# Comparison against a row of column numbers held in PSUM, and relu on ScalarE with the row sum on GpSimd in the collecting stage

## The chip, the cores and the metric

The kernel runs on one core of one Trainium2 chip (trn2). The metric is the device time of one execution in microseconds. Three runs of the kernel before gave 3946.91, 3949.83 and 3951.83 us; the median is 3949.83 us. The engines are called by the profile's names: PE (TensorE, matmul; PEld is its weight load), DVE (VectorE), ACT (ScalarE), POOL (GpSimd) and SP (SyncE, which issues DMAs).

## The reference

Four graph layers over 50000 nodes of 128 features run one after the other, each added to its input and layer-normalised. The edges are sorted by their destination, and every layer sums, for each node, rows that its incoming edges gather. Cut to what matters:

```python
# layer 0 (gin)
agg = segment_sum(h[src], dst, N);  z = relu(((1 + eps) * h + agg) @ W1 + b1) @ W2 + b2
x = layernorm(x + relu(layernorm(z + h) * gamma + beta))
# layer 1 (two graph convolutions, hidden width 256), layer 2 (one propagation)
conv(x, W, b) = segment_sum((x @ W)[src] * norm, dst, N) + b          # with self loops
x = layernorm(x + relu(conv(relu(conv(x, W1, b1)), W2, b2)))
x = layernorm(x + relu(0.9 * propagate(x) + 0.1 * x))
# layer 3
msg = alphas[rels] * (x @ w_rel[rels])[src]                            # one row for each edge
vrps = zeros.at[dst].add(msg).at[dst].add((x @ update)[dst])           # count(dst) * x @ update
x = layernorm(x + relu(vrps))
```

## The kernel before

The 50000 rows are cut into 98 groups of 4 tiles of 128 rows. The program is a chain of stages with a barrier between them, and each stage sweeps over the 98 groups: ten steps are written out, then a loop whose body holds eight steps, then the tail. The stages are gin (layer 0), gcn (the first convolution), gcn2 (the second, in the profile also named gcn_), appnp (layer 2), msg (the messages of layer 3) and col (the collecting stage, which sums the messages and makes the output).

In all stages but msg a group's segment sum is a product on PE. DVE compares, for each of the group's 4 tiles and 2 (sometimes 3) windows of edges, the destination of each edge (`dst_win`) with the column numbers 0 to 127 (`iota_row`): 128 x 1024 elements in one instruction (L453), and 128 x 512 more for the 13 groups of 98 with a third window. The result `sel` is a matrix of ones and zeros, by which PE multiplies the edges' rows (L415). DVE may run ahead by as many groups as there are `sel` buffers: two in gcn, four elsewhere.

In gin, gcn, gcn2, appnp and msg the edges' rows come by indirect DMAs: POOL issues four for each group (L385, 128 rows each), and every second group copies 8 columns of row numbers first (L379). They land in a ring of eight groups, and POOL waits there for PE to have read the old rows.

In gcn2 and appnp (`propagate`) the order on DVE within a step is: `rd` (L1192 or L1195), the first mix of `u` (L1203 or L1205, 128 x 512), the statistics (L468), `nm` (L1215), their merging (L474), the second mix with relu (L1223, 128 x 512), L478, the comparison L453, and the reciprocal L482.

In col SP loads two tables by plain DMAs: the rows of x into `xin` and the messages into `ring`. POOL multiplies x by the count of incoming edges (`xc`, L1571). PE transposes that (L1586), ACT copies the transpose out of PSUM (L1631), and PE adds its product by `update` (L419) to the window sums (L415). DVE takes the relu of the sums and adds x (L1651, `mix`), and makes the statistics (L468), the negated mean times scale `nm` (L1663), the merging L474, L478 and L482. ACT takes the root (L1625) and normalises (L1620, four instructions), and issues the store. The stages' lags are written in L1548; each engine works through its own list in order, and semaphores alone join them.

Of the kernel before, what the change touches and what calls it, by code (L numbers as in the profile page):

```python
# [7 lines left out]
ALU = mybir.AluOpType  # L8
ACT = mybir.ActivationFunctionType
# [13 lines left out]
def build(nc, x, src, dst, ea1, ea2, etype, eps, W1, b1, W2, b2, gamma, beta,  # L23
# [42 lines left out]
    with ExitStack() as whole:  # L66
# [382 lines left out]
        def build_sel(dve, q, sel, done):  # L449


            def compare(first, n):
                return nc.vector.tensor_tensor(  # L453
                    sel[:, first:first + n, :],
                    dst_win[:, bass.ds(q * (G * WIN) + first, n)].unsqueeze(2).to_broadcast([P, n, P]),
                    iota_row[:].unsqueeze(1).to_broadcast([P, n, P]), ALU.is_equal)
            compare(0, G * (WIN - 1))
            first = win_off[0:1, bass.ds(q, 1), 0:1].rearrange("p g w -> p (g w)")
            with dve.If(dve.value_load(first, min_val=0, max_val=2 * RING * G - 1) > RING * G - 1):  # L459
                compare(G * (WIN - 1), G).then_inc(done, 1)  # L460
            with dve.Else():
                nc.vector.memset(sel[:, G * WIN - 1, 0:1], 0.0).then_inc(done, 1)
# [432 lines left out]
        def gcn_hidden():  # L895
          with ExitStack() as ctx:
# [18 lines left out]
            aTp, hTp, zp = ps("aTp", [P, G * P]), ps("hTp", [P, H2, G * P]), ps("zp", [P, G, D])  # L915
            (idx_in, turn, sel_ready, sums_ready, own_ready, a_ready, aT_turned, aT_ready, h_done, hT_ready, z_done,
# [113 lines left out]
            @block.vector  # L1030
            def _(dve):
                def step(s, m, on):
                    if on(SEL):
                        q, b = s - SEL, (m - SEL) % 2
                        if on(SEL + 2):
                            dve.wait_ge(sums_ready, q - 1)
                        build_sel(dve, q, sel[b], sel_ready)
                    if on(TURN):
                        q, b = s - TURN, (m - TURN) % 2
                        dve.wait_ge(sums_ready, q + 1)  # L1040
                        dve.wait_ge(own_ready, G * (q + 1))
# [15 lines left out]
        def propagate(pre, from_t, res_t, to_t, keep):  # L1057
          bias_form = keep is None
          with ExitStack() as ctx:
# [24 lines left out]
            sums = [ps(f"sums{i}", [P, G, D]) for i in range(2)]  # L1084
            (idx_in, turn, sel_ready, sums_ready, xr_ready, v_ready, mix, stat, rs_ready, nm_ready, y_ready,
# [94 lines left out]
            def _(dve):  # L1180
                nc.vector.tensor_scalar(dscale[:], dinv[:], 1.0 if bias_form else keep, None,
# [3 lines left out]
                def step(s, m, on):  # L1185
# [332 lines left out]
        def collect():  # L1518
          with ExitStack() as ctx:
# [44 lines left out]
            def _(pool):  # L1564
# [9 lines left out]
                sweep(step, COUNT)(pool)  # L1574

            @block.tensor
            def _(pe):
                kept = []
                def step(s, m, on):
# [8 lines left out]
                    if on(SUM):  # L1588
# [8 lines left out]
                        if on(SUM + 2):  # L1597
                            pe.wait_ge(mix, q - 1)
# [5 lines left out]
            def _(act):  # L1604
                def step(s, m, on):
# [20 lines left out]
                    if on(TURN):  # L1626
# [4 lines left out]
                        nc.scalar.copy(xT[b][:], xTp[b][:].rearrange("p t d -> p (t d)")).then_inc(xT_ready, 1)  # L1631
                sweep(step, STORE)(act)
# [5 lines left out]
            def _(dve):  # L1638
                def step(s, m, on):
                    if on(SEL):  # L1640
# [3 lines left out]
                        build_sel(dve, q, sel[(m - SEL) % 4], sel_ready)  # L1644
# [58 lines left out]
```

## Time and profile before

| | us |
|---|---|
| median of three runs | 3949.83 |
| the profiled execution | 3938.41 |
| its span | 3936.7 |
| PE busy | 3174.5 (81%) |
| DVE busy | 2787.0 (71%) |
| POOL busy | 2700.8 (69%) |
| ACT busy | 2422.0 (62%) |

The profile is of one execution. Its own time is 11.4 us under the median of the runs, 0.3%. The shares of the table are means over stages with different limits, so each stage has to be read by itself: which engine has work left all the time, and what the others wait for. The page cuts the span into 40 slices of 98.4 us; the gathering stages gcn, gcn2 and appnp lie in slices 9 to 27, col in the last four.

### The profile page before, as it was taken

What the parts mean: (1) busy time and instruction counts of PE and PEld (TensorE: products, weight loads), DVE (VectorE), ACT (ScalarE), POOL (GpSimd) and SP (SyncE); (2) the same over time, 40 slices, a digit from 0 to 9 for tenths busy, and PEclk for the clock granted to TensorE, in tenths of its full rate; (3) what the DMA queues carried; (4) which work ended last, traced back from release to release, by engine and by line L of the source; (5) the groups of instructions that cost most, each with busy time, mean ns of one, the idle gap of its engine ahead of it and who ended that gap; (6) DMA issues with size and microseconds to landing.
All of it is one profiled execution on the core that took longest, in us unless ns stands there. A gap on an engine that the chain in (4) does not pass through costs nothing. (4 is left out here: it accounts for less than half of the span.)

```text
span 3936.7 us, 95019 instructions
## 1 busy us (share of the span) xinstructions
PE 3174.5 (81%) x19081; PEld 2506.1 (64%) x19082; DVE 2787.0 (71%) x10005; ACT 2422.0 (62%) x7362; POOL 2700.8 (69%) x2512
## 2 busy tenths in 40 slices
PE   0988888867999995666674766667999999978887
PEld 0877777756888884666674666663444444448887
DVE  3799899883434343776774776675888888869998
ACT  0566666665666664766774767674666666645555
POOL 3888777617777754777766787767888888842322
PEclk9999999988999997888887888788999999989999
DMA  2233333324444435666654555442222222236765
GB/s 54 79 106 107 102 102 104 97 69 127 133 133 132 134 105 140 195 183 185 196 152 115 140 140 143 137 115 65 64 64 63 63 62 64 63 94 179 202 196 149
DMA packets 741313, 467.81 MB, mean 119 GB/s; under 512 B 53347, under 2 KB 709518, under 8 KB 741102
## 3 DMA queue, kind: packets, MB, share of 16 engines
q1 hardware_dynamic: 419246, 207.71, 18.7%
q0 software_dynamic: 63296, 129.40, 13.0%
q10 hardware_dynamic: 258560, 128.39, 11.4%
q8 instruction: 71, 1.16, 0.1%
q14 instruction: 140, 1.15, 0.1%
HBM read 311.03 MB, written 154.25 MB: 118 GB/s over the span
## 5 line engine op out<-in xcount | busy, mean ns | idle before, releaser
L415 PE MATMUL gcn_sums<-gcn_ring,gcn_sel 128*128 x3344 | 533.1, 304 | 248.9 <-DMA gcn_ring<-yz_t,gcn_idx 73.8
L1394 PE MATMUL msg_rel<-msg_relw,msg_xsT 128*128 128x512 f32 x1568 | 724.7, 606 | 7.3 <-DVE msg_odd L1494 1.7
L415 PEld LDWEIGHTS gcn_sums<-gcn_ring,gcn_sel 128*128 128x128 f32 x3344 | 477.9, 213 | 269.7 <-issue 266.2
L1439 ACT ACTIVATE msg_parts<-msg_rel,msg_coef 128x128 f32<-128x128 f32 x1568 | 446.9, 368 | 297.9 <-PE msg_rel L1394 297.9
L1394 PEld LDWEIGHTS msg_rel<-msg_relw,msg_xsT 128*128 128x128 f32 x1568 | 282.4, 190 | 373.3 <-issue 235.5
L453 DVE TENSOR_TENSOR gcn_sel<-dst_win,iota_row 128x1024 f32<-128x1024 f32 (+1 forms) x222 | 255.1, 1159 | 341.3 <-PE gcn_sums L415 327.6
L415 PE MATMUL appnp_sums<-appnp_ring,appnp_sel 128*128 x1672 | 322.7, 327 | 207.7 <-DMA appnp_ring<-y_t,appnp_idx 83.3
L385 POOL DMA_INDIRECT msg_xs<-x_t,msg_sidx x352 | 398.9, 1133 | 94.6 <-issue 94.5
L385 POOL DMA_INDIRECT gin_ring<-in_x,gin_idx x352 | 380.7, 1081 | 109.7 <-issue 92.5
L385 POOL DMA_INDIRECT appnp_ring<-y_t,appnp_idx x352 | 376.2, 1069 | 101.1 <-issue 89.8
L385 POOL DMA_INDIRECT gcn_ring<-y_t,gcn_idx x352 | 367.8, 1045 | 106.3 <-issue 102.0
L385 POOL DMA_INDIRECT gcn_ring<-yz_t,gcn_idx x352 | 370.9, 1054 | 101.1 <-issue 92.6
L415 PEld LDWEIGHTS appnp_sums<-appnp_ring,appnp_sel 128*128 128x128 f32 x1672 | 277.2, 232 | 226.9 <-issue 224.8
L1571 POOL TENSOR_TENSOR col_xc<-col_xin,cnt 128x512 f32<-128x512 f32 x98 | 113.2, 1155 | 289.0 <-PE col_xTp L1586 273.2
L415 PE MATMUL col_sums<-col_ring,col_sel 128*128 x1672 | 272.7, 289 | 42.6 <-issue 35.2
L415 PEld LDWEIGHTS col_sums<-col_ring,col_sel 128*128 128x128 f32 x1672 | 232.8, 200 | 55.1 <-issue 53.0
L1620 ACT ACTIVATE col_yo<-col_u,col_nm,col_rs 128x128 f32<-128x128 f32 x392 | 161.5, 482 | 161.7 <-DVE col_nm L1663 161.2
L1342 POOL TENSOR_TENSOR msg_parts<-msg_parts 128x1024 f32<-128x1024 f32 x98 | 231.7, 2364 | 28.6 <-ACT msg_parts L1439 26.9
L415 PE MATMUL gin_sums<-gin_ring,gin_sel 128*128 x1672 | 210.8, 280 | 43.5 <-DMA gin_ring<-in_x,src_idx 32.9
L1490 DVE TENSOR_SCALAR msg_even<-msg_rel,msg_coef 128x128 f32<-128x128 f32 x392 | 133.6, 341 | 151.6 <-PE msg_rel L1394 151.6
L415 PEld LDWEIGHTS gin_sums<-gin_ring,gin_sel 128*128 128x128 f32 x1672 | 200.1, 193 | 46.9 <-issue 45.6
L709 PE MATMUL gin_zTp<-ident,gin_agg 128*128 128x128 f32 x784 | 167.1, 296 | 75.1 <-ACT gin_agg L793 74.5
(223 smaller groups left out, 8355.3 us busy)
## 6 DMA issues: line engine op xcount, KB each, us to landing
y_t<-gin_yo ACTq DMA_DIRECT2D x98, 256.0 KB
gcn_yin<-y_t SPq DMA_DIRECT2D x98, 256.0 KB, 3.1
yz_t<-gcn_yo ACTq DMA_DIRECT2D x98, 256.0 KB, 2.4
gcn_yin<-yz_t SPq DMA_DIRECT2D x98, 256.0 KB, 3.4
gcn_rin<-y_t SPq DMA_DIRECT2D x98, 256.0 KB, 4.2
y_t<-gcn_yo ACTq DMA_DIRECT2D x98, 256.0 KB
appnp_yin<-y_t SPq DMA_DIRECT2D x98, 256.0 KB, 3.0
x_t<-appnp_yo ACTq DMA_DIRECT2D x98, 256.0 KB
```

The lines of the kernel that those rows point to most:

```text
L385: nc.gpsimd.indirect_dma_start(out=tabs[0][:, m * G + t, 0:D], out_offset=None, in_=tabs[1][:, :], in_offset=bass.IndirectOffsetOnAxis(ap= ...
L415: ins = nc.tensor.matmul(sums[t], sel[:, i * G + t, :], rows[:, bass.ds(((where[t] + i) & last) * (D + 1), sums[t].shape[-1])], start=(i = ...
L453: return nc.vector.tensor_tensor(sel[:, first:first + n, :], dst_win[:, bass.ds(q * (G * WIN) + first, n)].unsqueeze(2).to_broadcast([P, n ...
L709: nc.tensor.matmul(to, agg[b][:, t, 0:D], ident[:], start=True, stop=False)
L1342: nc.gpsimd.tensor_tensor(half, half, parts[w][:, 2:4, :, :], ALU.add).then_inc(rested, 1)
L1394: ins = nc.tensor.matmul(rel[t % 2][:, h * B // 2:(h + 1) * B // 2, :].rearrange("p b d -> p (b d)"), xsT[:, c, t * P:(t + 1) * P], relw[: ...
L1439: nc.scalar.activation(parts[c][:, i - DV, t, :], rel[t % 2][:, i, :], ACT.Copy, scale=coef[:, c, t, i:i + 1]).then_inc(scaled, 1)
L1490: ins = nc.vector.tensor_scalar(to, rel[t % 2][:, i, :], coef[:, c, t, i:i + 1], None, ALU.mult)
L1571: nc.gpsimd.tensor_tensor(xc[b][:], xin[:, slot, :, :], cnt[:, bass.ds(q * G, G)].unsqueeze(2).to_broadcast([P, G, D]), ALU.mult).then_inc ...
L1620: nc.scalar.activation(yo[b][:, t, :], u[c][:, t, :], ACT.Identity, bias=nm[b][:, t:t + 1], scale=rs[c][:, t:t + 1]).then_inc(y_ready, 1)
```

## The change

1. In gcn, gcn2, appnp and col DVE first copies `iota_row` into a PSUM tensor `line` (128 x 128), and `build_sel` reads the column numbers from there. The destinations are still read from SBUF, and `sel` is still written to SBUF. gin keeps `iota_row`.
2. In col the instruction L1651 of DVE is replaced by two: ACT takes the relu of `sums` out of PSUM into the new SBUF buffer `rl` (two of them), and POOL adds `rl` and `xin` into `u`. A step RELU is put in at lag 3, so all later steps of a group come one step later; PE now waits for the relu where it waited for the mix.

```diff
-        def build_sel(dve, q, sel, done):
+        def build_sel(dve, q, sel, done, line=iota_row):
...
-                    iota_row[:].unsqueeze(1).to_broadcast([P, n, P]), ALU.is_equal)
+                    line[:].unsqueeze(1).to_broadcast([P, n, P]), ALU.is_equal)
...
+            line, line_ready = ps("line", [P, P]), sem("gcn_line_ready")
...
+                nc.vector.tensor_copy(line[:], iota_row[:]).then_inc(line_ready, 1)
+                dve.wait_ge(line_ready, 1)
...
-                        build_sel(dve, q, sel[b], sel_ready)
+                        build_sel(dve, q, sel[b], sel_ready, line)
...
-            COUNT, SEL, TURN, SUM, MIX, STAT, ROOT, SHIFT, NORM, STORE = 0, 1, 1, 2, 3, 4, 5, 6, 7, 8
+            COUNT, SEL, TURN, SUM, RELU, MIX, STAT, ROOT, SHIFT, NORM, STORE = 0, 1, 1, 2, 3, 4, 5, 6, 7, 8, 9
...
+                    if on(MIX):
+                        q, b, slot = s - MIX, (m - MIX) % 2, (m - MIX) % RING
+                        pool.wait_ge(rl_ready, q + 1)
+                        if on(MIX + 4):
+                            pool.wait_ge(y_ready, G * (q - 3))
+                        nc.gpsimd.tensor_tensor(u[(m - MIX) % 4][:], rl[b][:], xin[:, slot, :, :],
+                                                ALU.add).then_inc(mix, 1)
...
-                            pe.wait_ge(mix, q - 1)
+                            pe.wait_ge(rl_ready, q - 1)
...
+                    if on(RELU):
+                        q, b = s - RELU, (m - RELU) % 2
+                        act.wait_ge(sums_ready, q + 1)
+                        if on(RELU + 2):
+                            act.wait_ge(mix, q - 1)
+                        nc.scalar.activation(rl[b][:], sums[b][:], ACT.Relu).then_inc(rl_ready, 1)
...
-                    if on(MIX):
-                        q, b, slot = s - MIX, (m - MIX) % 2, (m - MIX) % RING
-                        dve.wait_ge(sums_ready, q + 1)
-                        dve.wait_ge(x_in[slot], nth(q, slot, RING))
-                        if on(MIX + 4):
-                            dve.wait_ge(y_ready, G * (q - 3))
-                        nc.vector.scalar_tensor_tensor(out=u[(m - MIX) % 4][:], in0=sums[b][:], scalar=0.0, in1=xin[:, slot, :, :],
-                                                       op0=ALU.max, op1=ALU.add).then_inc(mix, 1)
```

How the instructions stand now. DVE, one step of the loop of col, before:

```order
L453 TENSOR_TENSOR col_sel<-dst_win,iota_row 128x1024
L459 ISA
L459 TENSOR_LOAD win_off
L459 ISA x2
L459 COMPARE_AND_BRANCH
L453 ISA
L453 TENSOR_TENSOR col_sel<-dst_win,iota_row 128x512
L459 UNCONDITIONAL_BRANCH
L462 MEMSET col_sel 128x1
L461 UNCONDITIONAL_BRANCH
L1651 SCALAR_TENSOR_TENSOR col_u<-col_sums,col_xin 128x512
L468 BN_STATS col_st<-col_u 128x6 x4
```

and after, DVE at the same place, where `nm` has become line 1680:

```order
L453 TENSOR_TENSOR col_sel<-dst_win,col_line 128x1024
L459 ISA
L459 TENSOR_LOAD win_off
L459 ISA x2
L459 COMPARE_AND_BRANCH
L453 ISA
L453 TENSOR_TENSOR col_sel<-dst_win,col_line 128x512
L459 UNCONDITIONAL_BRANCH
L462 MEMSET col_sel 128x1
L461 UNCONDITIONAL_BRANCH
L468 BN_STATS col_st<-col_u 128x6 x4
L1679 REGISTER_ALU
```

The mix is gone from between the comparison and the statistics, and the comparison reads `col_line` in the place of `iota_row`. POOL, the loop of col, before (its only work there is `xc`):

```order
L1571 TENSOR_TENSOR col_xc<-col_xin,cnt 128x512
L1571 ISA
L1571 TENSOR_TENSOR col_xc<-col_xin,cnt 128x512
L1571 ISA
L1571 TENSOR_TENSOR col_xc<-col_xin,cnt 128x512
```

and after, POOL at the same place:

```order
L1580 TENSOR_TENSOR col_xc<-col_xin,cnt 128x512
L1587 ISA
L1588 TENSOR_TENSOR col_u<-col_rl,col_xin 128x512
L1580 ISA
L1580 TENSOR_TENSOR col_xc<-col_xin,cnt 128x512
L1587 ISA
L1588 TENSOR_TENSOR col_u<-col_rl,col_xin 128x512
```

Each `xc` is now followed by the sum of a group four steps older. ACT, one step of that loop, after:

```order
L1629 DMA out<-col_yo 128x4x128
L1636 ACTIVATE col_yo<-col_u,col_nm,col_rs 128x128 x4
L1640 REGISTER_ALU
L1641 ACTIVATE col_rs<-col_rv 128x4
L1644 REGISTER_ALU
L1647 COPY col_xT<-col_xTp 128x512
L1653 ACTIVATE col_rl<-col_sums 128x512
```

The relu (L1653) is new and stands last in ACT's step.

## Rows read from the trace of the kernel before

**Rows 1.** Stretches (gcn, gcn2, in col): us, busy (count) by engine, PEclk, DMA share, GB/s.
```profile
882.00:1480.00 598.00, 566.57 (x3901) 472.46 (x3902) 234.84 (x580) 389.50 (x1039) 440.24 (x437) 0.98 0.47 127
1480.00:2070.00 590.00, 392.39 (x2581) 372.24 (x2579) 391.53 (x1560) 393.69 (x1297) 425.19 (x437) 0.82 0.62 176
...
3600.00:3900.00 300.00, 266.37 (x2172) 257.35 (x2171) 283.75 (x1051) 168.47 (x453) 88.32 (x76) 0.95 0.68 196
```

**Rows 2.** Groups by line, POOL: count, busy us, mean ns, idle before.
```profile
L385 POOL DMA_INDIRECT appnp_ring<-y_t,appnp_idx x352 | 376.2, 1069 | 101.1 <-issue 89.8 <-POOL appnp_idx L379 6.9 <-PE appnp_sums L419 4.3
L385 POOL DMA_INDIRECT gcn_ring<-yz_t,gcn_idx x352 | 370.9, 1054 | 101.1 <-issue 92.6 <-POOL gcn_idx L379 7.0 <-PE gcn_sums L419 1.5
...
L379 POOL COPY appnp_idx<-src_idx 128x8 int32 x44 | 18.4, 418 | 0.2
```

**Rows 3.** Timeline of gcn, DVE and POOL: start us, duration us, idle before.
```profile
1099.91 1.13 DVE L1045 SCALAR_TENSOR_TENSOR gcn_a<-gcn_sums,dinv,gcn_own 128x128 f32<-128x128 f32 x4
...
1104.48 1.23 DVE L453 TENSOR_TENSOR gcn_sel<-dst_win,iota_row 128x1024 f32<-128x1024 f32 x1 [3.44 <-PE gcn_sums L415]
...
1104.92 1.61 POOL L385 DMA_INDIRECT gcn_ring<-y_t,gcn_idx  x1 [0.30 <-issue]
```

**Rows 4.** Timeline of POOL, first and last gather that a comparison delays.
```profile
1538.31 1.50 POOL L385 DMA_INDIRECT gcn_ring<-yz_t,src_idx  x1 [0.30 <-issue]
...
2619.76 1.54 POOL L385 DMA_INDIRECT appnp_ring<-y_t,appnp_idx  x1 [0.30 <-issue]
```

**Rows 5.** Timeline of gcn2: two gathers of POOL, and the first mix on DVE.
```profile
1671.18 1.52 POOL L385 DMA_INDIRECT gcn_ring<-yz_t,gcn_idx  x1 [0.31 <-issue]
...
1672.10 0.69 DVE L1203 TENSOR_TENSOR gcn_u<-gcn_v,cb2r 128x512 f32<-128x512 f32 x1
...
1673.01 0.94 POOL L385 DMA_INDIRECT gcn_ring<-yz_t,gcn_idx  x1 [0.30 <-issue]
```

**Rows 6.** Groups by line in col, 3600 to 3900 us.
```profile
L415 PE MATMUL col_sums<-col_ring,col_sel 128*128 x1266 | 206.6, 289 | 33.6 <-issue 29.7 <-DVE col_u L1651 1.9 <-ACT col_xT L1631 1.8
...
L1651 DVE SCALAR_TENSOR_TENSOR col_u<-col_sums,col_xin 128x512 f32<-128x512 f32 x75 | 51.6, 689 | 3.0 <-PE col_sums L419 2.4
```

**Rows 7.** Single lines over the program: ns min/median/max, then first and last start.
```profile
L1663 DVE SCALAR_TENSOR_TENSOR col_nm<-col_mv,col_rs x98: 136/146/1022, 3543.1 to 3927.7; 128x4 f32<-128x4 f32 x98
...
L478 DVE TENSOR_SCALAR col_rv<-col_mv x98: 169/170/1001, 3536.2 to 3926.1; 128x4 f32<-128x4 f32 x98
...
L692 POOL TENSOR_TENSOR gin_xb<-gin_xin,b2r x98: 1262/1277/1779, 106.2 to 828.9; 128x512 f32<-128x512 f32 x98
...
L1571 POOL TENSOR_TENSOR col_xc<-col_xin,cnt x98: 1038/1039/2123, 3519.0 to 3905.8; 128x512 f32<-128x512 f32 x98
...
L1651 DVE SCALAR_TENSOR_TENSOR col_u<-col_sums,col_xin x98: 676/690/693, 3531.1 to 3922.2; 128x512 f32<-128x512 f32 x98
...
L1205 DVE SCALAR_TENSOR_TENSOR appnp_u<-appnp_xr,appnp_v x98: 679/692/766, 2112.1 to 2654.8; 128x512 f32<-128x512 f32 x98
```

**Rows 8.** Timeline in col, from one comparison to the next.
```profile
3706.93 1.65 ACT L1620 ACTIVATE col_yo<-col_u,col_nm,col_rs 128x128 f32<-128x128 f32 x4 [1.07 <-DVE col_nm L1663]
...
3707.78 1.23 DVE L453 TENSOR_TENSOR col_sel<-dst_win,iota_row 128x1024 f32<-128x1024 f32 x1
...
3708.58 0.56 ACT L1631 COPY col_xT<-col_xTp 128x512 f32<-128x512 f32 x1
...
3708.94 0.69 DVE L1651 SCALAR_TENSOR_TENSOR col_u<-col_sums,col_xin 128x512 f32<-128x512 f32 x1
...
3709.55 0.86 DVE L468 BATCH_NORM_STATS2 col_st<-col_u 128x6 f32<-128x128 f32 x4
...
3710.33 0.14 DVE L1663 SCALAR_TENSOR_TENSOR col_nm<-col_mv,col_rs 128x4 f32<-128x4 f32 x1
...
3710.98 0.17 DVE L478 TENSOR_SCALAR col_rv<-col_mv 128x4 f32<-128x4 f32 x1
...
3711.32 1.23 DVE L453 TENSOR_TENSOR col_sel<-dst_win,iota_row 128x1024 f32<-128x1024 f32 x1
```

More of the change, by code:

```diff
@@ L1084, in propagate @@
             sums = [ps(f"sums{i}", [P, G, D]) for i in range(2)]
+            line, line_ready = ps("line", [P, P]), sem(pre + "line_ready")
             (idx_in, turn, sel_ready, sums_ready, xr_ready, v_ready, mix, stat, rs_ready, nm_ready, y_ready,
@@ L1180, in _ @@
             def _(dve):
+                nc.vector.tensor_copy(line[:], iota_row[:]).then_inc(line_ready, 1)
+                dve.wait_ge(line_ready, 1)
                 nc.vector.tensor_scalar(dscale[:], dinv[:], 1.0 if bias_form else keep, None,
@@ L1231, in step @@
                             dve.wait_ge(sums_ready, q - 3)
-                        build_sel(dve, q, sel[(m - SEL) % 4], sel_ready)
+                        build_sel(dve, q, sel[(m - SEL) % 4], sel_ready, line)
                     if on(STAT):
@@ L1534, in collect @@
             yo = [sb(f"yo{i}", [P, G, D]) for i in range(2)]
+            rl = [sb(f"rl{i}", [P, G, D]) for i in range(2)]
             st = [sb(f"st{i}", [P, G, 6]) for i in range(2)]
@@ L1538, in collect @@
             sums, xTp = ([ps(f"{n}{i}", [P, G, D]) for i in range(2)] for n in ("sums", "xTp"))
+            line, line_ready = ps("line", [P, P]), sem("col_line_ready")
             (sel_ready, sums_ready, xc_ready, x_turned, xT_ready, mix, stat, rs_ready, nm_ready, y_ready,
@@ L1545, in collect @@
             y_out = [sem(f"col_y_out{i}") for i in range(2)]
-            passed = sem("col_dve_passed")
+            passed, rl_ready = sem("col_dve_passed"), sem("col_rl_ready")
             block = open_block()
-            COUNT, SEL, TURN, SUM, MIX, STAT, ROOT, SHIFT, NORM, STORE = 0, 1, 1, 2, 3, 4, 5, 6, 7, 8
+            COUNT, SEL, TURN, SUM, RELU, MIX, STAT, ROOT, SHIFT, NORM, STORE = 0, 1, 1, 2, 3, 4, 5, 6, 7, 8, 9
             LATE = SUM - LAG_HI
@@ L1573, in step @@
                                                 ALU.mult).then_inc(xc_ready, 1)
-                sweep(step, COUNT)(pool)
+                    if on(MIX):
[5 more added lines that the diff above has]
+                                                ALU.add).then_inc(mix, 1)
+                sweep(step, MIX)(pool)
             @block.tensor
@@ L1638, in _ @@
             def _(dve):
+                nc.vector.tensor_copy(line[:], iota_row[:]).then_inc(line_ready, 1)
+                dve.wait_ge(line_ready, 1)
                 def step(s, m, on):
@@ L1643, in step @@
                             dve.wait_ge(sums_ready, q - 3)
-                        build_sel(dve, q, sel[(m - SEL) % 4], sel_ready)
-                    if on(MIX):
-                        q, b, slot = s - MIX, (m - MIX) % 2, (m - MIX) % RING
-                        dve.wait_ge(sums_ready, q + 1)
-                        dve.wait_ge(x_in[slot], nth(q, slot, RING))
-                        if on(MIX + 4):
-                            dve.wait_ge(y_ready, G * (q - 3))
-                        nc.vector.scalar_tensor_tensor(out=u[(m - MIX) % 4][:], in0=sums[b][:], scalar=0.0, in1=xin[:, slot, :, :],
-                                                       op0=ALU.max, op1=ALU.add).then_inc(mix, 1)
+                        build_sel(dve, q, sel[(m - SEL) % 4], sel_ready, line)
                     if on(STAT):
```

## The prediction

> **What bounds the kernel now.** I read the busy time by stretch first, to see which engine has work all the time in which stage. In gcn PE is busy 566.57 of 598 us; it waits for little but the first gathers. In gcn2 no engine is near that: PE 392, DVE 392, ACT 394, POOL 425 of 590 [rows 1]. The groups by line say why: POOL's idle time before a gather of gcn2 is 101.1 us over 352 gathers, 92.6 of it "issue", so 0.29 us before each, and only 1.5 us of it is for PE. Busy plus issue, 1.054 + 0.29 us times four a group, is 5.4 us, which with the copies is nearly the whole 5.6 us of a group. POOL never rests there, so gcn2 and appnp go at the pace of its gathers [rows 2]. In the 300 us inside col DVE is busy 283.75, 95%, PE 266.37 and POOL 88 [rows 1]; 75 groups pass, 4.00 us each [rows 6]. DVE bounds col, with PE close behind.
>
> Next I looked at what a gather costs. Undelayed it takes 0.94 us [rows 5]; the means are 1.054 and 1.069 [rows 2]. The timeline shows the difference: the comparison of gcn runs from 1104.48 to 1105.71, the gather that starts inside it at 1104.92 takes 1.61 us and ends 0.82 us after the comparison does. So the gather stood still until the comparison was over. DVE's L1045, which has its first operand in PSUM and one tensor in SBUF, delays none: 74 gathers of gcn start during it and take 0.949 us in the mean; the row at 1099.91 is one run of it [rows 3]. What delays POOL is a DVE instruction with both tensors in SBUF. It works the other way too: `nm` in col (two SBUF inputs, 0.146 us in the median) reaches 1.02 us, and L478 reaches 1.00 us, against 0.17; in each of these cases POOL's `xc` was running. The mix L1651, PSUM and SBUF, never goes over 0.693 us, though 21 of its 98 runs started during an `xc` [rows 7].
>
> **Comparison from PSUM, gathering stages.** I went through the gathers of gcn2 and appnp against DVE's instructions. A comparison delays 33 gathers in each, 66 in all, from 1538.31 to 2619.76 us; the mean excess over 0.94 us is 0.67 us (the first 0.56, the last 0.60), together 44 us [rows 4]. The short copies of row numbers are delayed too: their mean in appnp is 0.418 us where 0.20 is undelayed; the comparisons' part is 5.2 us there and 2.6 in gcn2, 8 us [rows 2]. That is 52 us that goes if the comparison frees the way as L1045 does. The other DVE instructions with two SBUF tensors stay: L1203 or L1205 and L1223, two each group. Some of the gain is given back to them. The row shows it: the gather at 1671.18, delayed to 1.52 us, is followed by one at 1673.01 that takes 0.94, because the mix L1203 (1672.10 to 1672.79) was over by then. Without the delay the next gather would have started at 1672.43, inside the mix, and stood 0.36 us [rows 5]. I take this for half of the 85 delays (66 gathers, 19 copies), with 0.30 us each: 13 us. Net 39 us. The upper bound is 52, nothing given back. The lower is 20: every delay meets another (85 x 0.30 = 26 back), and POOL, now ahead, waits a further 5 us for the ring.
>
> The Trainium skill (SBUF — State Buffer, section Who interferes with whom) says that an instruction of VectorE with two SBUF inputs contends with GpSimd instructions that read SBUF, and that descriptor generation should escape it because it needs the write side (marked there as inferred). The gather at 1104.92 [rows 3] speaks against that last part. By the rule the delays have another cause and this term is 0; that is a rival below.
>
> In gcn the same delays cost POOL more, but PE is busy throughout, and the comparison there waits for PE, not PE for it. I take 1 us, for the first groups; bounds 0 and 4. The copy of `iota_row` at a stage's start is a short instruction while PE waits for the first gathers: 0.
>
> The comparison's own time with an operand in PSUM is not in the trace. The nearest rows are L1651 with PSUM (0.690 us) and L1205 without (0.692), both 128 x 512 [rows 7]: 0 more. From the other side, L1045's four instructions of 128 x 128 take 1.13 us [rows 3], 0.28 each with overlap; I allow up to 0.05 us more a comparison and take 0.05. It lies under other work everywhere but in col, where it is in the sum. The Trainium skill (VectorE: DVE Perf Modes, The TRN2 errata) gives a fixed 120 cycles with a PSUM source against 58, which at 0.96 GHz would be 0.065 us, or 6 us over col; the two medians do not show it.
>
> **Collecting stage.** DVE's step without stalls is 3.54 us from one comparison to the next (3707.78 to 3711.32). The mix takes 0.61 of it (3708.94 to 3709.55) [rows 8]. That leaves 2.93, with the PSUM read 2.98. To that come 0.08 for third windows (13 of 98, 0.61 each), as now. The comparison is no longer held up by `xc`, but `nm` and L478 still are, and POOL now works 1.04 (`xc`) + 1.28 (the sum, priced by L692, also 128 x 512 with two SBUF tensors) = 2.32 us a group instead of 1.04 [rows 7]. ACT gets a relu of 0.56 us, as the copy at 3708.58 [rows 8]; ACT is busy 168 of 300 us, 2.25 a group, and goes to 2.8: hidden. The sums on PE wait for the relu, which is ready earlier than the mix was.
>
> What the stalls come to I work out by following one loop. Call T the end of `nm`. ACT normalises from T+0.07 for 1.65 us [rows 8], POOL's sum needs that buffer and runs T+1.80 to T+3.07, and `xc` of the next step is queued behind it (0.1 us later, 1.04 us). The next `nm` would come at T+2.83: it stands for the sum until 3.07 and ends at 3.22; now `xc` runs 3.22 to 4.27, and L478, due 0.50 after `nm` at 3.72, stands until 4.27. The step after that is late by this, so its `nm` (due 6.60) finds the next `xc` (6.39 to 7.43) and ends at 7.58. Then L478 is free and it begins again. So the steps alternate between 3.22 and 4.36 us, 3.79 in the mean, of which 0.81 is stalls. Now 44 runs of `nm`, 9 of L478 and 15 comparisons that meet `xc` lose 29 us together, 0.30 a group, and 3.54 + 0.08 + 0.30 is 3.92 of the 4.00 measured. With the 0.08 left over and the 0.08 for third windows the new step is 3.95. Gain: 0.05 x 98 = 5 us.
>
> The bounds. Below: if the phases fall well, PE is next. Its busy time is 266.37/75 = 3.55 us a group, with all its "issue" idle (29.7) it is 3.95 [rows 1, 6]; a part of that idle is waiting for DVE that the view cannot name, so I take the middle, 3.75: a gain of 25 us. Above: the 4.36 step every time, which with 0.16 is 4.52: 0.52 x 98 = 51 us lost.
>
> **Sum.** -39 (gcn2, appnp) - 1 (gcn) - 5 (col) = -45 us. The profiled execution took 3938.4 us, of which the span is 3936.7: 3893. It lies 11.4 us under the median of the runs, 3949.8, with which the changed kernel is compared: 3905 us.
>
> **Rivals.**
> 1. Everything frees: 52 us in the gathers, 25 in col, 1 in gcn: 3872 us. For it: DVE loses 0.61 us a group and POOL is idle for most of col. Against: POOL's idle time is what lets `nm` through now. 15%.
> 2. The gathers are not freed (the skill's rule above: what holds them is not the second SBUF input). Only col moves: 3945 us. Against it, 74 undelayed gathers during L1045. 8%.
> 3. The gathers' gain is mostly given back to the mixes, 20 us, and col as forecast: 3924 us. 10%.
> 4. The loop `nm`, normalise, sum, `xc`, `nm` rules in every step of col: +51. It decides as soon as `nm` comes due after the sum has ended, so that it always meets `xc`; a DVE step of 3.2 us or more (slower PSUM read, third windows) is enough. With 39 from the gathers this gives 3962 us (9%), with 20 from them 3981 us (8%): the slower side.
> My own forecast has 50%.
>
> **Chances and range.** Faster or slower by 0.2% is 7.9 us, about what a measurement of this kernel can tell from none. Faster: forecast, rivals 1 and 3, and a little of 2: 0.76. Same: most of 2, the edge of 4: 0.09. Slower: 0.15. The range goes from rival 1 to beyond the first case of rival 4: 3868 to 3966. The forecast's own range is 3885 to 3930.
>
> **What would show it.** In the profile after, gathers of gcn have a mean near 0.95 us with none over 1.2; those of gcn2 and appnp 1.00 to 1.02, delayed only beside L1203, L1205 and L1223; gcn2 and appnp each some 20 us shorter and gcn as long as before. The comparison takes 1.21 to 1.28 us, in col too, and never 2. In col `nm` has a mean over 0.5 us, L478 over 0.3, POOL is busy 2.3 us a group, and a group takes near 3.95 us. If gathers beside a comparison still take 1.5 us, the mechanism is wrong; if a group of col takes 3.75 or 4.5, the loop is.

## The result: 2.5% faster, and the time of it

The changed kernel took 3854.86 us (four runs, 3845.61 to 3857.54), the kernel before 3950.83 us beside it: a ratio of 0.9753, 95% interval 0.9734 to 0.9772. That is 96 us less where 45 were forecast (3905 us), and below the range, which began at 3868. The profiled execution, the fastest of the four, took 3845.6 us against 3938.4; the span is 3843.9 against 3936.7.

First, where the 93 us of the span come from. The stages of gathers can be told apart by their 392 gathers each. From the start of a stage's first gather to the end of its last, worked out from the starts and durations of L385, it is

| us | gin | gcn | gcn2 | appnp | msg | last gather of msg to the end (col) |
|---|---|---|---|---|---|---|
| before | 722.2 | 567.6 | 538.2 | 549.6 | 791.0 | 472.7 |
| after | 725.1 | 565.2 | 513.3 | 514.7 | 790.9 | 438.4 |
| difference | +2.9 | -2.4 | -24.9 | -34.9 | -0.1 | -34.3 |

gin and msg were not changed. So both halves of the forecast came out too small: -60 in gcn2 and appnp where -39 stood, -34 in col where -5 stood. The stretches of after that answer to [rows 1] (gcn, gcn2, inside col; the columns are the same):

```profile
886.00:1482.00 596.00, 566.57 (x3901) 472.39 (x3902) 234.72 (x581) 389.39 (x1039) 379.43 (x437) 0.98 0.46 127
1482.00:2058.00 576.00, 375.51 (x2582) 354.53 (x2580) 395.66 (x1579) 400.22 (x1313) 400.22 (x437) 0.86 0.64 182
3541.00:3741.00 200.00, 185.37 (x1613) 183.56 (x1613) 163.22 (x739) 152.76 (x393) 127.63 (x113) 0.98 0.78 221
```

In gcn POOL (the last engine) has 61 us less to do than before and PE the same 566.57. In gcn2 it has 25 us less and the stage is as much shorter. In col the order of the engines has turned: PE is at 93%, DVE at 82%, where DVE was at 95% before. Next the groups of POOL by line, in gcn (first two), gcn2 and appnp, for [rows 2]:

```profile
L385 POOL DMA_INDIRECT gcn_ring<-y_t,gcn_idx x352 | 333.1, 946 | 143.7 <-issue 106.3 <-PE gcn_sums L415 36.7 <-POOL gcn_idx L379 0.7
L379 POOL COPY gcn_idx<-src_idx 128x8 int32 (+1 forms) x45 | 8.5, 190 | 30.3 <-PE gcn_sums L415 30.2
...
L385 POOL DMA_INDIRECT gcn_ring<-yz_t,gcn_idx x352 | 349.8, 994 | 101.1 <-issue 92.9 <-POOL gcn_idx L379 7.0 <-PE gcn_sums L419 1.2
...
L385 POOL DMA_INDIRECT appnp_ring<-y_t,appnp_idx x352 | 350.0, 994 | 101.1 <-issue 92.6 <-POOL appnp_idx L379 7.0 <-PE appnp_sums L419 1.5
L379 POOL COPY appnp_idx<-src_idx 128x8 int32 (+1 forms) x45 | 13.2, 293 | 0.1
```

A gather of gcn takes 0.946 us, and what POOL no longer loses to the comparison it waits for PE: 36.7 us before gathers and 30.2 before copies. In gcn2 and appnp the mean is 0.994 where [rows 2] had 1.054 and 1.069, and the idle time before them is 101.1 us as before: POOL still goes without rest. The pair of rows that answers to [rows 3]:

```profile
1106.52 1.22 DVE L453 TENSOR_TENSOR gcn_sel<-dst_win,gcn_line 128x1024 f32<-128x1024 f32 x1 [3.44 <-PE gcn_sums L415]
...
1107.26 0.94 POOL L385 DMA_INDIRECT gcn_ring<-y_t,gcn_idx  x1 [0.97 <-PE gcn_sums L415]
```

The gather starts inside the comparison and takes 0.94 us, not 1.61. The comparison takes 1.22 us, as from SBUF.

In col, 3541 to 3741 us, by line, for [rows 6]:

```profile
L415 PE MATMUL col_sums<-col_ring,col_sel 128*128 x931 | 144.8, 280 | 14.6 <-DVE col_sel L462 12.5 <-DVE col_sel L453 2.1
...
L1588 POOL TENSOR_TENSOR col_u<-col_rl,col_xin 128x512 f32<-128x512 f32 x56 | 71.1, 1270 | 53.8 <-ACT col_yo L1636 53.8
...
L453 DVE TENSOR_TENSOR col_sel<-dst_win,col_line 128x1024 f32<-128x1024 f32 (+1 forms) x58 | 69.6, 1203 | 4.8 <-issue 2.9 <-PE col_sums L419 1.2
L1580 POOL TENSOR_TENSOR col_xc<-col_xin,cnt 128x512 f32<-128x512 f32 x57 | 59.3, 1040 | 19.0 <-PE col_xTp L1602 19.0
L468 DVE BATCH_NORM_STATS2 col_st<-col_u 128x6 f32<-128x128 f32 x228 | 49.7, 281 | 24.2 <-POOL col_u L1588 21.1 <-issue 1.2
...
L1647 ACT COPY col_xT<-col_xTp 128x512 f32<-128x512 f32 x57 | 33.4, 585 | 47.5 <-PE col_xTp L1602 47.5
```

57 groups pass in these 200 us, 3.51 each, where it was 4.00; over groups 17 to 80 the mean is 3.59. DVE waits for POOL (21.1), POOL for ACT (53.8), ACT for PE (47.5); PE's own idle is 14.6 us in seven holes of 2.1 us, one for each turn of its loop of eight groups. In this stretch PE never waits between the holes: by the starts of its matmuls, a turn without a third window is 224 matmuls every 0.112 us, 25.0 us, and the hole, 27.4 us together in three of the four such turns, so 3.42 a group. In the fourth, some 17 matmuls soon behind the hole start 0.21 us apart, which costs 1.6 us more; the granted clock there is 0.50 (3569 to 3571 us), the lower of its two levels (1.2 GHz, not 2.4). `nm` (L1680) and L478 no longer stall often: 0.161 and 0.183 us in the mean here. The timeline shows how a step runs, for [rows 8]:

```profile
3639.68 0.14 DVE L1680 SCALAR_TENSOR_TENSOR col_nm<-col_mv,col_rs 128x4 f32<-128x4 f32 x1
...
3640.66 1.22 DVE L453 TENSOR_TENSOR col_sel<-dst_win,col_line 128x1024 f32<-128x1024 f32 x1
3640.68 1.27 POOL L1588 TENSOR_TENSOR col_u<-col_rl,col_xin 128x512 f32<-128x512 f32 x1 [0.94 <-ACT col_yo L1636]
3641.03 0.58 ACT L1647 COPY col_xT<-col_xTp 128x512 f32<-128x512 f32 x1 [0.33 <-PE col_xTp L1602]
...
3641.91 1.04 POOL L1580 TENSOR_TENSOR col_xc<-col_xin,cnt 128x512 f32<-128x512 f32 x1
...
3642.00 1.64 ACT L1636 ACTIVATE col_yo<-col_u,col_nm,col_rs 128x128 f32<-128x128 f32 x4
...
3642.89 0.14 DVE L1680 SCALAR_TENSOR_TENSOR col_nm<-col_mv,col_rs 128x4 f32<-128x4 f32 x1
```

`nm` ends at 3639.82, but ACT normalises with it only from 3642.00: ahead of that stand the end of the last normalisation, the root, the copy, which waits for PE's transposes, and the relu. In the median ACT starts 2.16 us after `nm` ends; before it was 0.12. The sum falls beside the comparison and `xc` beside the statistics, which it does not disturb.

### The profile page after: what moved, and what is told of

It is laid out like the page before. It is cut to its first block and busy times, and to the rows that moved or that the text cites. A ratio compares the mean times of both kernels' runs of the same rounds, so it can differ in the third digit from the quotient of the medians.

```text
span 3843.9 us, 95174 instructions
## 1 busy us (share of the span) xinstructions
PE 3134.1 (82%) x19081; PEld 2474.1 (64%) x19082; DVE 2722.8 (71%) x9911; ACT 2470.1 (64%) x7460; POOL 2692.9 (70%) x2610
## 3 DMA queue, kind: packets, MB, share of 16 engines
q0 software_dynamic: 63296, 129.40, 12.7%
## 5 line engine op out<-in xcount | busy, mean ns | idle before, releaser
L415 PE MATMUL gcn_sums<-gcn_ring,gcn_sel 128*128 x3344 | 520.4, 299 | 237.6 <-ACT gcn_v L1174 74.8
L415 PEld LDWEIGHTS gcn_sums<-gcn_ring,gcn_sel 128*128 128x128 f32 x3344 | 465.4, 208 | 259.3 <-issue 256.0
L453 DVE TENSOR_TENSOR gcn_sel<-dst_win,gcn_line 128x1024 f32<-128x1024 f32 (+1 forms) x222 | 254.1, 1154 | 329.6 <-PE gcn_sums L415 329.4
L385 POOL DMA_INDIRECT msg_xs<-x_t,msg_sidx x352 | 398.8, 1133 | 94.6 <-issue 94.5
L385 POOL DMA_INDIRECT gin_ring<-in_x,gin_idx x352 | 381.3, 1083 | 107.2 <-issue 93.5
L385 POOL DMA_INDIRECT gcn_ring<-y_t,gcn_idx x352 | 333.1, 946 | 143.7 <-issue 106.3
L385 POOL DMA_INDIRECT appnp_ring<-y_t,appnp_idx x352 | 350.0, 994 | 101.1 <-issue 92.6
L385 POOL DMA_INDIRECT gcn_ring<-yz_t,gcn_idx x352 | 349.8, 994 | 101.1 <-issue 92.9
L415 PE MATMUL col_sums<-col_ring,col_sel 128*128 x1672 | 260.6, 282 | 25.9 <-DVE col_sel L462 12.5
L709 PEld LDWEIGHTS gin_zTp<-ident,gin_agg 128*128 128x128 f32 x784 | 125.0, 201 | 154.4 <-ACT gin_agg L793 101.0
L983 PEld LDWEIGHTS gcn_zp<-cw,gcn_hT 128*128 128x128 f32 x1568 | 190.4, 192 | 48.1 <-issue 48.1
```

The lines of the kernel that those rows point to most:

```text
L385: nc.gpsimd.indirect_dma_start(out=tabs[0][:, m * G + t, 0:D], out_offset=None, in_=tabs[1][:, :], in_offset=bass.IndirectOffsetOnAxis(ap= ...
L415: ins = nc.tensor.matmul(sums[t], sel[:, i * G + t, :], rows[:, bass.ds(((where[t] + i) & last) * (D + 1), sums[t].shape[-1])], start=(i = ...
L453: return nc.vector.tensor_tensor(sel[:, first:first + n, :], dst_win[:, bass.ds(q * (G * WIN) + first, n)].unsqueeze(2).to_broadcast([P, n ...
L709: nc.tensor.matmul(to, agg[b][:, t, 0:D], ident[:], start=True, stop=False)
L983: ins = nc.tensor.matmul(zp[:, t, :], hT[b][:, h, t * P:(t + 1) * P], cw2[:, h, :], start=(h == 0), stop=(h == H2 - 1))
```

## The experiments

All twelve runs are in this table. The gather stages and the end are from the first gather to the last and from msg's last gather to the end, as above; "a group" is the mean step of col over its groups 17 to 80, from the ends of L482 (L483 in e6). e6, e11 and e12 leave out a part of the work, as said below.

| kernel | median us | ratio (95%) | gcn2 | appnp | end | a group |
|---|---|---|---|---|---|---|
| before | | | 538.2 | 549.6 | 472.7 | 4.00 |
| after | 3854.9 | 0.9753 (0.9734-0.9772) | 513.3 | 514.7 | 438.4 | 3.59 |
| e1 three stages | 3888.9 | 0.9854 (0.9827-0.9880) | 516.0 | 514.0 | 472.4 | 3.97 |
| e2 col from SBUF | 3867.0 | 0.9803 (0.9776-0.9830) | 514.0 | 515.9 | 451.1 | 3.78 |
| e3 no split | 3878.4 | 0.9830 (0.9804-0.9856) | 515.4 | 514.0 | 459.4 | 3.85 |
| e4 mixes too | 3805.9 | 0.9644 (0.9617-0.9671) | 493.1 | 493.0 | 437.5 | 3.59 |
| e5 mixes only | 3893.9 | 0.9863 (0.9830-0.9896) | 536.6 | 535.5 | 437.0 | 3.59 |
| e6 no comparison in col | 3856.7 | 0.9774 (0.9729-0.9819) | 516.7 | 514.1 | 437.8 | 3.53 |
| e7 relu first | 3882.1 | 0.9837 (0.9804-0.9869) | 517.3 | 515.1 | 466.3 | 3.89 |
| e8 line in SBUF | 3928.2 | 0.9948 (0.9927-0.9970) | 545.3 | 543.9 | 454.8 | 3.82 |
| e9 comparison ahead | 3940.3 | 0.9996 (0.9974-1.0019) | 559.4 | 560.8 | 435.9 | 3.59 |
| e10 e4, relu ahead of copy | 3791.9 | 0.9601 (0.9567-0.9635) | 493.0 | 493.1 | 440.5 | 3.62 |
| e11 one transpose | 3856.4 | 0.9769 (0.9649-0.9889) | 513.3 | 518.2 | 434.0 | 3.54 |
| e12 one transpose, col from SBUF | 3869.8 | 0.9803 (0.9718-0.9888) | 512.6 | 517.2 | 451.6 | 3.79 |

A stage that two kernels have in common differs by up to 5 us from run to run, gin by up to 11 (722 to 733).

### Each part by itself: e1, e2, e3, e8

e1 keeps col as it was. e2 and e3 undo one of col's two edits:

```diff
 # e2: the split stays
-                        build_sel(dve, q, sel[(m - SEL) % 4], sel_ready, line)
+                        build_sel(dve, q, sel[(m - SEL) % 4], sel_ready)
...
 # e3: PSUM stays, the mix is DVE's again
+                        nc.vector.scalar_tensor_tensor(out=u[(m - MIX) % 4][:], in0=sums[b][:], scalar=0.0, in1=xin[:, slot, :, :],
+                                                       op0=ALU.max, op1=ALU.add).then_inc(mix, 1)
...
 # e8: all four stages, gcn shown
-            line, line_ready = ps("line", [P, P]), sem("gcn_line_ready")
+            line, line_ready = sb("line", [P, P]), sem("gcn_line_ready")
```

> The comparison reads its column numbers from PSUM in gcn, gcn2 and appnp; col is the kernel before, line for line. Theory (POOL's queue of gathers sets the pace of gcn2 and appnp, PE that of gcn): gcn2 and appnp are shorter by what their gathers and copies were delayed by and no longer are, 25 and 35 us as in the changed kernel, gcn by 0 to 4, col stays at 417 us: 60 to 64 us less than before, ratio 0.984. Rival (what the prediction held, that a part is given back to the mixes and the gain is 40 us): ratio 0.990.

> The changed kernel, but in col the comparison reads iota_row from SBUF as before; relu on ACT and the sum on POOL stay. Theory (the two edits of col need each other: POOL's sum and xc run beside the comparison, and only a comparison with its row in PSUM leaves them alone): comparison and POOL's sum exclude each other, DVE's 2.86 us of a group grow by about the sum's 1.27 to 4.1 us, or POOL's operations grow and hold PE up; col is 405 to 425 us long, that is 23 to 43 us slower than the changed kernel. Rival (the gain of col comes from DVE losing the mix, whatever the comparison reads, since DVE has 0.6 us of slack in a step of 3.5): col stays at 382 to 390 us.

> PSUM comparison in all four stages, but in col DVE keeps its mix and ACT and POOL have what they had before. Theory (the mix on DVE is what kept the step at 4.00 us): DVE has 3.54 - 0.09 = 3.45 us of work in a step, with the same waits as before 3.9 us; col is about 408 us, 26 us slower than the changed kernel. Rival (it is the comparison's source that freed col): col is 385 to 392 us.

> The changed kernel with `line` in SBUF, a copy of iota_row, in all four stages. Theory (PSUM as the source is what matters, not that the row is a fresh copy): gathers are delayed as before (means near 1045 ns), gcn2 and appnp last 538 and 550 us, col as with iota_row and the split, 395 us; in sum 70 to 75 us over the changed kernel, ratio 0.992 to 0.996. Rival (the place of the row in SBUF matters): near the changed kernel.

e1 came as the theory had it: gcn2 and appnp as in after, col as before, 0.9854. e8 did too, 73 us over after where 70 to 75 were expected, and shows that it is PSUM: with the same copy of the row in SBUF the gathers of gcn2 are delayed as ever.

```profile
L385 POOL DMA_INDIRECT gcn_ring<-yz_t,gcn_idx x352 | 376.7, 1070 | 101.0 <-issue 90.7 <-POOL gcn_idx L379 6.9 <-PE gcn_sums L419 3.4
```

The mean is 1.070 us. After the result I had expected that the two edits of col need each other. They do not: the split alone gives 21.6 us (472.7 to 451.1), the PSUM row alone 13.3 (472.7 to 459.4), both 34.3. e3, 21.0 us over after, comes near its theory (26) and not its rival (3 to 10); its comparisons take 128 us over col where they took 140 before, since they no longer stand for `xc`. For e2 the 12.7 us over after fall between the two theories. How it runs there is seen from 3545 to 3745 us, by line:

```profile
L1587 POOL TENSOR_TENSOR col_u<-col_rl,col_xin 128x512 f32<-128x512 f32 x54 | 92.4, 1711 | 52.4 <-ACT col_yo L1635 52.4
L1635 ACT ACTIVATE col_yo<-col_u,col_nm,col_rs 128x128 f32<-128x128 f32 x219 | 90.2, 482 | 42.2 <-DVE col_nm L1676 42.2
...
L478 DVE TENSOR_SCALAR col_rv<-col_mv 128x4 f32<-128x4 f32 x54 | 34.8, 645 | 1.8
...
L1676 DVE SCALAR_TENSOR_TENSOR col_nm<-col_mv,col_rs 128x4 f32<-128x4 f32 x54 | 24.7, 457 | 0.0
```

The sum stands for the comparison (1.71 us in place of 1.27), `nm` and L478 stand for POOL (0.46 and 0.65), and ACT waits for `nm` again. This is the loop that the prediction described, and it costs 3.78 us a group; but it is the loop of the kernel with the row in SBUF.

### Where a gather is delayed: e4, e5, e9

e4 also puts what the mixes read into PSUM. ACT writes `xr` there, four banks, and the bias row is copied there as `line` is. e5 is e4 with the comparison of gcn2 and appnp from SBUF. e9 is the changed kernel with that comparison from SBUF and moved ahead of the second mix.

```diff
-            xr = sb("xr", [P, 4, G, D])
+            xr = ps("xr", [P, 4, G, D])
+            shift, shift_ready = ps("shift", [P, D]), sem(pre + "shift_ready")
...
-                            nc.vector.tensor_tensor(u[c][:], v[b][:], tiles(cb2r), ALU.add).then_inc(mix, 1)
+                            nc.vector.tensor_tensor(u[c][:], v[b][:], tiles(shift), ALU.add).then_inc(mix, 1)
```

> The changed kernel, and in gcn2 and appnp the scaled rows xr that ACT writes stand in PSUM (four banks) and so does the bias row of the first mix of gcn2: no mix of these stages has both inputs in SBUF any more. Theory (delays of POOL's queue are paid one for one): the 18.5 us of each stage by which gathers are still delayed and the 3.2 and 4.7 us of the copies go, 45 us together; 3810 us, ratio 0.964. Rival (another limit comes up next, the landing of the rows or PE at the lower clock, or mixes that read PSUM become longer): 0 to 20 us, ratio over 0.970.

> As the changed kernel in gcn and col; in gcn2 and appnp the comparison reads both inputs from SBUF as before, and the mixes have xr and the bias row in PSUM. Theory (each operation with two SBUF inputs delays the gathers that fall on it, and neither sees the other): the delays by the comparison stay as before, 45 to 52 us with the copies, those by the mixes, 41 us before, go: gcn2 and appnp together 41 us less than before, 19 us more than the changed kernel. Rival (what the prediction held: a gather freed of one delay runs into the next, so the comparison's delays grow when the mixes' go): the comparison's delays sum to 55 us or more, the two stages together 30 us less than before at most.

> As the changed kernel in gcn and col; in gcn2 and appnp the comparison reads iota_row from SBUF, and stands ahead of the second mix on DVE instead of behind it. Theory (shield: what DVE operation delays POOL is the first of two that stand back to back, since POOL, once let through, needs nothing of the sort for about 1.1 us): the comparison delays a gather or copy in 70 or more of the steps of a stage (39 of 93 in gcn2 and 38 of 93 in appnp before), the second mix in under 20 (53 and 59 before). Rival (each operation catches what falls on it, wherever it stands, as the prediction had it): the counts stay near those of before, within 12. Time: by the theory about as before in gcn2 and appnp, 538 and 550 us within 10, since one 1.2 us delay takes the place of two shorter ones.

e4 took 3805.9 us against 3810 forecast. Groups of gcn2 and appnp:

```profile
L385 POOL DMA_INDIRECT gcn_ring<-yz_t,gcn_idx x352 | 333.4, 947 | 101.1 <-issue 92.6 <-POOL gcn_idx L379 7.0 <-PE gcn_sums L419 1.5
...
L385 POOL DMA_INDIRECT appnp_ring<-y_t,appnp_idx x352 | 333.2, 947 | 101.1 <-issue 93.2 <-POOL appnp_idx L379 7.0 <-PE appnp_sums L419 0.9
```

No gather is delayed any more, and both stages last 493 us. After still had 43 us of delays in the two (17.7 in gathers of each, 3.2 and 4.7 in copies), and in e4 they are 20.2 and 21.7 us shorter: delays in POOL's queue are paid one for one, down to a pace of 0.947 us and the issue between.

e5 went against my theory and as its rival had it. The mixes' delays are gone, but the comparison's have grown from 53 us (45.2 in gathers, 7.8 in copies, both stages together) to 85, so that gcn2 gains 1.6 us and appnp 14. Why this way and not the other? Three timelines tell it, DVE and POOL in gcn2. Before:

```profile
1663.83 0.66 DVE L1223 SCALAR_TENSOR_TENSOR gcn_u<-gcn_u,gcn_xr 128x512 f32<-128x512 f32 x1
1664.04 1.27 POOL L385 DMA_INDIRECT gcn_ring<-yz_t,gcn_idx  x1 [0.30 <-issue]
...
1664.48 1.22 DVE L453 TENSOR_TENSOR gcn_sel<-dst_win,iota_row 128x1024 f32<-128x1024 f32 x1
1665.61 0.94 POOL L385 DMA_INDIRECT gcn_ring<-yz_t,gcn_idx  x1 [0.30 <-issue]
```

e5:

```profile
1703.14 0.65 DVE L1231 SCALAR_TENSOR_TENSOR gcn_u<-gcn_u,gcn_xr 128x512 f32<-128x512 f32 x1
1703.38 0.94 POOL L385 DMA_INDIRECT gcn_ring<-yz_t,gcn_idx  x1 [0.31 <-issue]
...
1703.78 1.22 DVE L453 TENSOR_TENSOR gcn_sel<-dst_win,iota_row 128x1024 f32<-128x1024 f32 x1
1704.63 1.19 POOL L385 DMA_INDIRECT gcn_ring<-yz_t,gcn_idx  x1 [0.30 <-issue]
```

e9:

```profile
1699.87 1.19 DVE L453 TENSOR_TENSOR gcn_sel<-dst_win,iota_row 128x1024 f32<-128x1024 f32 x1
1700.37 1.51 POOL L385 DMA_INDIRECT gcn_ring<-yz_t,gcn_idx  x1 [0.31 <-issue]
1700.99 0.69 DVE L1232 SCALAR_TENSOR_TENSOR gcn_u<-gcn_u,gcn_xr 128x512 f32<-128x512 f32 x1
...
1702.18 0.94 POOL L385 DMA_INDIRECT gcn_ring<-yz_t,gcn_idx  x1 [0.30 <-issue]
```

Before, the mix ends at 1664.49 and the gather that it held at 1665.31, 0.82 us later; for that time it is not held up by the comparison, which runs from 1664.48. The next gather comes 0.30 us later and is due to be caught 0.12 us after its start (0.94 - 0.82), at 1665.73: the comparison ended at 1665.70. So a gather held by the second mix carries POOL past the comparison behind it. In e5 nothing holds the first gather, and the comparison catches the next. In e9 it is the comparison that catches, and the mix behind it that is passed. Over all steps of gcn2, counted from the records:

| gcn2, 93 steps | first mix holds | second mix holds | comparison holds |
|---|---|---|---|
| before | 26 | 53 | 39 (10 of the 53 steps whose second mix held, 29 of the other 40) |
| after | 36 | 41 | 0 |
| e5 | 0 | 0 | 76 |
| e9 | 25 | 18 | 69 |

appnp has the same pattern (25, 59, 38; after 34, 55, 0; e5 75; e9 27, 18, 70), and in gcn, which has no mixes before the comparison, 93 of 104 comparisons hold one (third windows included). The shield is seen in after too: in gcn2 the second mix holds in 5 of the 36 steps whose first mix held, and in 36 of the other 57. e9's counts are about what the shield theory said. Its time is not: the stages are 21 and 11 us longer than before. The comparison's delays have doubled, from 53 us to 106 with the copies (128 gathers instead of 68, 0.73 us each instead of 0.66), while the mixes' have only fallen from 49 to 29. One long delay did not take the place of two short ones.

### What sets the pace of col: e6, e11, e12, e7, e10

e6 leaves out the 128 x 1024 comparison of col but for the first groups; e11 and e12 leave out three of PE's four transposes of a group from the eighth group on.

```diff
 # e6 (main is true in the first groups alone)
+            if main:
                 compare(0, G * (WIN - 1))
...
 # e11, e12
-                        for t in range(G):
+                        for t in range(0 if isinstance(s, int) and s < 8 else G - 1, G):
                             ins = nc.tensor.transpose(xTp[b][:, t, :], xc[b][:, t, :], ident[:])
```

> The changed kernel with the 128 x 1024 comparison of col left out but for the first seven groups (PE multiplies by old matrices, as often as before). Theory (in the changed kernel PE sets the pace of col, 3.5 us a group): DVE loses 1.2 us of work a group and col stays at 382 us, within 5. Rival (the loop over DVE, ACT and POOL sets the pace): col is 340 to 365 us.

> The changed kernel, but from the eighth group of col on PE transposes only one of a group's four tiles (the others keep old rows): 0.82 us of PE's 3.2 a group are left out, nothing of DVE, ACT or POOL. Theory (PE sets the pace of col in the changed kernel, and ACT, DVE and POOL have 0.5 us or more of room in a step): 3.0 to 3.2 us a group, the time from the last gather to the end falls from 438 to 390 to 410 us. Rival (the loop over DVE, ACT and POOL binds as closely as PE does): 425 us or more.

> The same left out, on the kernel whose comparison in col reads its row from SBUF. Theory (there, at 3.8 us a group, the loop of DVE and POOL binds, in which comparison, POOL's sum, nm and L478 wait for each other): the time from the last gather to the end stays at 451 us within 8. Rival (PE binds there too, at the lower clock): it falls by 20 us or more, as in the other.

The same 200 us, 3545 to 3745, in e6, e11 and e12 (columns as in the stretches above, one fence for each kernel):

```profile
3545.00:3745.00 200.00, 185.05 (x1610) 183.25 (x1609) 98.92 (x679) 152.33 (x392) 127.25 (x112) 0.98 0.78 220
```

```profile
3545.00:3745.00 200.00, 177.20 (x1438) 173.23 (x1438) 184.36 (x717) 153.04 (x393) 127.82 (x113) 0.94 0.76 220
```

```profile
3545.00:3745.00 200.00, 176.17 (x1396) 169.06 (x1396) 188.34 (x700) 145.81 (x375) 146.31 (x108) 0.94 0.72 210
```

In e6 DVE falls to 99 us of 200 and col stays, 437.8 us. PE, not DVE, sets the pace of the changed kernel, as its turns without a wait say as well.

e11 missed: col is 4 us shorter, within the spread between runs, and not 30 or more. A part of the miss is in the expectation. Its 0.82 us a group is three times the 0.275 us that a transpose takes, but transposes overlap. Two stretches of PE, the first in after, the second in e11:

```profile
3639.72 0.61 PE L415 MATMUL col_sums<-col_ring,col_sel 128*128 x4
...
3640.39 0.60 PE L1602 MATMUL col_xTp<-ident,col_xc 128*128 128x128 f32 x4
3640.83 0.61 PE L415 MATMUL col_sums<-col_ring,col_sel 128*128 x4
```

```profile
3653.95 0.80 PE L415 MATMUL col_sums<-col_ring,col_sel 128*128 x4 [3.02 <-DVE col_sel L462]
...
3654.86 1.07 PE L415 MATMUL col_sums<-col_ring,col_sel 128*128 x4
...
3656.14 1.06 PE L415 MATMUL col_sums<-col_ring,col_sel 128*128 x4
```

Four transposes pass in 0.44 us (3640.39 to 3640.83), so three are 0.34 us a group, 2.7 a turn. Of that, the hole takes 0.9 back (3.0 us instead of 2.1). Behind it, in every turn, 12 to 18 matmuls start 0.21 us apart or more (the six from 3654.86 take 1.28 us), 1.4 to 1.8 us in all; in after three turns of seven have this. The granted clock of the 200 us is 0.94 where it was 0.98. The rest is waits of PE inside the turn, up to 1.5 us, which after does not have: DVE is at 92%, and `nm` and L478 stall again. So DVE's loop stands close behind PE, at no more than the 3.54 us a group of e11, but that it alone binds there is not shown. e12, with the row in SBUF, does not move (451.6 against 451.1 of e2), PE waits 0.6 to 3.2 us in a turn besides the hole, and DVE is at 94%: there this loop sets the pace, at 3.79.

e7 puts the relu first in ACT's step, e10 (built on e4) ahead of the copy only.

> The changed kernel, but in each step of col ACT takes the relu first, ahead of normalisation, root and copy, so that POOL's sum starts up to 2.6 us earlier in the step. Theory A (it is PE that sets the pace, and POOL's two operations delay only the few small two-input instructions of DVE): col within 5 us of the changed kernel's 382. Theory B (the gain of col rests on where POOL's sum lies, beside the comparison): nm or L478 wait 0.5 us or more in most steps, and col is 10 to 30 us longer.

> The kernel with the comparison's row, xr and the bias row in PSUM, and in col ACT takes the relu ahead of the copy of PE's transposes instead of behind it. Theory (PE sets the pace of col and ACT has 0.8 us of waiting a group, all of it ahead of that copy): the relu moves into that wait and col stays at 382 us within 3; 3806 us. Rival (as when the relu stood first: ACT then waits for PE's sums and its copy comes late): col 10 to 30 us longer, 3816 to 3836 us. A gain of more than 3 us would say that PE waited for ACT.

For e7 theory A missed, and theory B has the time right but not the cause: col is 28 us longer, though neither `nm` nor L478 ever stalls (0.145 and 0.169 us in the mean). Its groups, 3545 to 3745:

```profile
L1588 POOL TENSOR_TENSOR col_u<-col_rl,col_xin 128x512 f32<-128x512 f32 x52 | 66.1, 1272 | 84.6 <-ACT col_yo L1642 84.6
...
L1635 ACT ACTIVATE col_rl<-col_sums 128x512 f32<-128x512 f32 x52 | 31.1, 597 | 61.4 <-POOL col_u L1588 36.0 <-PE col_sums L419 25.4
```

ACT stands 61 us before the relu, for POOL's sum and PE's sums, with the normalisation queued behind it, and POOL's sum stands 85 us for that normalisation. It is a new ring of waits between ACT and POOL, made by the order of one queue. In e10 the relu comes after the normalisation and the ring does not form. There ACT waits for `nm` and `nm` for POOL as in the predicted loop; single lines of its col, ns min/median/max:

```profile
L478 DVE TENSOR_SCALAR col_rv<-col_mv x98: 169/171/1289, 3436.4 to 3794.2; 128x4 f32<-128x4 f32 x98
...
L1684 DVE SCALAR_TENSOR_TENSOR col_nm<-col_mv,col_rs x98: 143/277/1203, 3443.2 to 3795.6; 128x4 f32<-128x4 f32 x98
```

`nm` has a mean of 0.43 us over 270 us inside col, and yet col lasts 440.5 us against 437.5. The stalls are there and cost 3 us at most, less than the spread between runs, because DVE has room for them while PE binds. Whether e10 is faster than e4 stays open: its median is 14 us lower, but the intervals meet (0.9567 to 0.9635 and 0.9617 to 0.9671), and e10's profiled execution took 3806.4 us. Both beat the changed kernel, e4 by 49 us.

## Why the prediction was wrong, step by step

- **What bounds the stages**: right. gcn goes by PE and gained 2.4 us (1 forecast, bounds 0 and 4); gcn2 and appnp go by POOL's queue. e4 confirms this for the queue.
- **What the comparison costs the gathers, 44 + 8 us**: right. Counted afterwards with one rule for all runs it was 45.2 and 7.8, and all of it went. The Trainium skill (SBUF — State Buffer, section Who interferes with whom) has the contention with two SBUF inputs, and e8 against after bears it out (1.070 and 0.994 us); its inferred exemption of descriptor generation does not hold here, as gathers at 0.947 us in e4 and 1.046 in e5 show.
- **The 13 us given back to the mixes**: this step failed, in sign. The mixes' delays were 49.3 us before and 41.7 after, gathers and copies of both stages, so 7.6 us came on top: 53 + 7.6 = 60.6, where the stages gained 59.8. The step let each freed gather run into a mix at the same odds. Freed gathers do run into the first mix more often (26 to 36 in gcn2), but a gather held there carries POOL past the second mix, 1.23 us behind (53 to 41). The row it was read from gives less, too: a gather from 1672.43 would end 0.82 us after the mix, at 1673.61, and lose 0.24 us, not 0.36. The give-back exists, but towards the operation that follows: from the mixes to the comparison (e5), not from the comparison to the mixes. The upper bound of 52 left this out too.
- **PSUM comparison, +0.05 us**: 0. Its median is 1.216 us in gcn and gcn2 and 1.221 in col, where the form from SBUF takes 1.22 to 1.23 undelayed. The fixed PSUM cost of the Trainium skill (VectorE: DVE Perf Modes, The TRN2 errata) is not seen in these durations.
- **The loop in col, 3.79 and 3.95 us a group**: this step failed. It took ACT to normalise 0.07 us after `nm`, as in the trace before. With PE as the bound ACT waits for PE's transposes first and normalises 2.2 us after `nm`, so POOL's two operations fall where they disturb nothing. And it added the stalls to the step as if DVE had no room. Even where its stalls are seen a group takes less than worked out: 3.54 in e11, 3.62 with `nm` at 0.43 us in e10, 3.78 with all its stalls in e2.
- **PE's floor in col, 3.75 us**: this failed as well, and it made the upper case too small (25 us; it was 34). It was built on 3.55 us of PE busy a group, and busy time is not fixed work. At the higher clock level 28 or 29 matmuls 0.112 us apart are 3.1 to 3.2 us; the rest of the 3.55 was slow matmuls behind the holes and short waits. In after it is 185.37/57 = 3.25 us, with the granted clock at 0.98 instead of 0.95 and the matmul at 280 instead of 289 ns (and 28.3 matmuls a group instead of 29.0, as fewer third windows fall into the stretch), and the idle is 14.6/57 = 0.26.
- **Rivals**: the first, everything frees, 3872 us at 15%, was the nearest and still 17 us too slow: its 52 us in the gathers were 60, and its 25 in col were 34. The second fell with the 0.946 us of gcn's gathers. The third had freed time given back to the mixes, and the fourth had the loop cost col 51 us: both have the wrong sign.

## What to carry to other kernels

When one of several operations that hold up a queue is removed, look at what stands right behind it. Here a held gather carried the queue past the neighbour, so freeing the first of two (e5) handed its delays to the second, and freeing the last gave its 53 us and 7 more. Before stalls are added to a step, ask which engine will bind afterwards, and work out its floor from the spacing of its instructions, not from busy time that holds short waits and a low clock, nor from durations that overlap. Where queues feed each other in a ring, as ACT and POOL in col, the place of a new instruction in its queue decided 28 us.

## What was not expected of the hardware

The hole in PE's work at each turn of its loop in col is 2.7 us before, about 2.1 in after and in e6, and 2.6 to 3.1 in e11. Behind it matmuls often start 0.21 us apart for a while instead of 0.112. The length of the hole alone does not decide this: it comes in every turn of e11 and in three of seven turns of after, where the holes hardly differ (2.05 to 2.33 us), and in e2 a hole of 2.7 us is followed by none. What decides it, and why the hole has these lengths, stays open. It costs about 1.6 us each time.
